# Attention and feed-forward block: two buffers for the spread inverses, ScalarE's queue for one head's moves, row block 0 landed in its own pass

### What does this kernel compute?

```python
xn = layernorm(x)                          # x: 1024 x 512
qkv = xn @ w_qkv.T                         # 8 groups of 4 query heads, 1 key and 1 value head, each 128 wide
scores = einsum('bskgd,btkd->bkgst', qh, kh) / sqrt(128)
probs = softmax(where(causal, scores, min))
attn = einsum('bkgst,btkd->bskgd', probs, vh)
s = attn.reshape(1, 1024, 4096) @ w_dense.T
h = relu(s0 * (xn @ sign(k0))) * 2         # sign: True is 1, False is -1
h = relu(s1 * (inh(h) @ sign(k1))) * 2     # inh: the last fifth of the inputs times -4
g = silu(s2 * (inh(h) @ sign(k2)))
out = x + s * g
```

### Which lines change?

There are two buffers for the spread inverses: even row blocks use `inv_rows`, odd ones a slot of `at_lo`, and the semaphore `inv_landed` is split by parity. The moves of head 3 in blocks 4 to 7 are issued from ScalarE's queue (`amove`). The landing of row block 0 leaves the end of the pass before (`land.8.0`, in the prologue too) and stands in its own pass (`land.0.0`). All orders of `body` and `last` are new; of them, the beginnings of ScalarE's and TensorE's lists are shown.

```diff
+LANDS = [1 if n < BY_DRAM else MOVES for n in range(BLOCKS)]
+LANDINGS = (sum(LANDS[0::2]), sum(LANDS[1::2]))
+
+ACT_HEADS = (3,)
...
-    act += hi(*values) + hi(("land", first, 0))
+    act += hi(*values)
...
-    pool = lo(*split) + [("zero_odd",)] \
-        + lo(("land", first, 0))
+    pool = lo(*split) + [("zero_odd",)]
...
 BODY = {
     "pe": """
-        scores.1.0 scores.1.1 unit.k.1.0 scores.1.2 scores.1.3 unit.k.1.1 scores.2.0 unit.k.1.2
-        scores.2.1 unit.k.1.3 scores.2.2 unit.q1.1.0 unit.q1.1.1 scores.2.3 scores.3.0 unit.q1.1.2
-        scores.3.1 unit.q1.1.3 unit.q3.1.0 unit.q3.1.1 scores.3.2 unit.q3.1.2 unit.q3.1.3
-        scores.3.3 weigh.0.0 unit.q0.1.0 unit.q0.1.1 unit.q0.1.2 unit.q0.1.3 unit.q2.1.0
-        unit.q2.1.1 unit.q2.1.2 unit.q2.1.3 weigh.1.0 unit.v.1.0 weigh.1.1 scores.4.0 unit.v.1.1
-        scores.4.1 unit.v.1.2 unit.v.1.3 dense.0.0 scores.4.2 scores.4.3 dense.0.1 dense.0.2
-        dense.0.3 weigh.2.0 weigh.2.1 weigh.2.2 scores.5.0 dense.1.0 scores.5.1 dense.1.1
-        dense.1.2 weigh.3.0 scores.5.2 scores.5.3 dense.1.3 weigh.3.1 weigh.3.2 weigh.3.3
...
+        unit.q2.1.0 scores.1.0 scores.1.1 unit.q2.1.1 scores.1.2 scores.1.3 unit.q2.1.2 scores.2.0
+        scores.2.1 unit.q2.1.3 scores.2.2 scores.2.3 unit.q0.1.0 unit.q0.1.1 scores.3.0
+        unit.q0.1.2 unit.q0.1.3 unit.q3.1.0 unit.q3.1.1 scores.3.1 scores.3.2 unit.q3.1.2
+        unit.q3.1.3 weigh.0.0 unit.k.1.0 unit.k.1.1 unit.k.1.2 scores.3.3 unit.k.1.3 unit.q1.1.0
+        unit.q1.1.1 unit.q1.1.2 unit.q1.1.3 unit.v.1.0 unit.v.1.1 unit.v.1.2 unit.v.1.3 scores.4.0
+        scores.4.1 vblocks.1 weigh.1.0 dense.0.0 scores.4.2 dense.0.1 scores.4.3 dense.0.2
+        dense.0.3 weigh.1.1 scores.5.0 weigh.2.0 unit.q0.0.0 scores.5.1 weigh.2.1 weigh.2.2
+        unit.q0.0.1 unit.q0.0.2 unit.q0.0.3 dense.1.0 scores.5.2 dense.1.1 dense.1.2 dense.1.3
+        scores.5.3 weigh.3.0 weigh.3.1 scores.6.0 weigh.3.2 weigh.3.3 unit.q3.0.0 scores.6.1
...
     "act": """
-        hi.split.wd0 hi.split.wd1 hi.split.wd2 exp.1.0 exp.1.1 exp.1.2 exp.1.3 exp.2.0 exp.2.1
-        hi.unit.k.1 hi.split.wd3 exp.2.2 exp.2.3 hi.unit.q1.1 exp.3.0 exp.3.1 hi.unit.q3.1 exp.3.2
-        hi.land.1.0 hi.land.1.1 exp.3.3 hi.weigh.0 hi.unit.q0.1 hi.split.q0 hi.split.q1
...
-        hi.weigh.7 hi.land.8.0
+        hi.split.wd0 hi.split.wd1 hi.split.wd2 exp.1.0 exp.1.1 exp.1.2 exp.1.3 exp.2.0
+        hi.unit.q2.1 exp.2.1 hi.split.wd3 exp.2.2 exp.2.3 hi.land.0.0 hi.unit.q0.1 hi.split.q0
+        exp.3.0 hi.unit.q3.1 exp.3.1 exp.3.2 hi.weigh.0 hi.unit.k.1 exp.3.3 hi.unit.q1.1
...
+        hi.split.v amove.4.0 exp.5.1 amove.4.1 hi.unit.q0.0 amove.4.2 hi.land.3.0 hi.land.3.1
+        hi.land.3.2 exp.5.2 hi.land.3.3 hi.weigh.2 amove.4.3 exp.5.3 exp.6.0 hi.land.4.0
...
+        def inv_row(i):
+
+            return at_lo[:, 1, :, :].bitcast(F32).rearrange("p h t -> p (h t)") if i % 2 else inv_rows[:, :]
...
-        inv_landed = sem("inv_landed")
+        inv_landed = [sem("inv_landed_even"), sem("inv_landed_odd")]
...
                         if kind != "prologue":
-                            sp.wait_ge(inv_landed, INV_LANDED0 + 16 * r.row_no(i - 2))
+                            sp.wait_ge(inv_landed[i % 2], INV_LANDED0 + r.inv_writes(i) - 16)
...
                             sp.sem_inc(inv_seen)
-                            sp.wait_ge(attn_scaled, r.row_no(i - 1))
-                        sp.dma_start(inv_rows[:, :], inv_d[i % 2, :, :].rearrange("p r -> (p r)")
-                                     .partition_broadcast(P)).then_inc(inv_landed, 16)
+                            if i % 2:
+                                sp.wait_ge(shared_done, r.shared_no(("dense", i - 2)) if i > 1 else r.shared0)
+                            else:
+                                sp.wait_ge(attn_scaled, r.row_no(i - 2))
+                        sp.dma_start(inv_row(i), inv_d[i % 2, :, :].rearrange("p r -> (p r)")
+                                     .partition_broadcast(P)).then_inc(inv_landed[i % 2], 16)
...
-                        for h in range(HEADS):
+                        for h in range(HEADS - len(ACT_HEADS)):
                             sp.dma_start(pt_lo[b * Q:(b + 1) * Q, slots, h * P:(h + 1) * P].bitcast(F32),
...
+                    if what == "amove":
+                        i, b = item
+                        act.wait_ge(flipped, r.flip_no(i, b))
+                        if b == 0:
+                            act.wait_ge(block_weighed, WEIGHED0 + PAIRS * g + LAND_AFTER[i])
+                        slots = slice(LAND_AT[i], LAND_AT[i] + i + 1)
+                        for h in ACT_HEADS:
+                            act.dma_start(pt_lo[b * Q:(b + 1) * Q, slots, h * P:(h + 1) * P].bitcast(F32),
+                                          prob_quadrants(i)[h * Q:(h + 1) * Q, :, b, :])\
+                               .then_inc(landed[i % 2], 16)
+                        continue
```

More of the change, by code:

```diff
@@ new lines @@
+        weigh.5.0 scores.7.1 unit.q2.0.1 unit.q2.0.2 weigh.5.1 scores.7.2 unit.q2.0.3 dense.3.0
+        scores.7.3 dense.3.1 weigh.5.2 dense.3.2 dense.3.3 unit.q1.0.0 weigh.5.3 unit.q1.0.1
+        weigh.5.4 unit.q1.0.2 weigh.5.5 weigh.6.6 unit.q1.0.3 weigh.6.5 weigh.6.4 weigh.6.3
+        unit.k.0.0 unit.k.0.1 weigh.6.2 unit.k.0.2 unit.k.0.3 dense.4.0 dense.4.1 dense.4.2
+        dense.4.3 weigh.6.1 unit.v.0.0 unit.v.0.1 scores.8.0 unit.v.0.2 unit.v.0.3 weigh.6.0
+        dense.5.0 scores.8.1 dense.5.1 dense.5.2 weigh.7.0 weigh.7.1 dense.5.3 weigh.7.2 weigh.7.3
@@ L187 @@
+        weigh.7.4 vblocks.0 scores.8.2 weigh.7.5 weigh.7.6 weigh.7.7 scores.8.3 dense.6.0
+        dense.6.1 dense.6.2 dense.6.3 dense.7.0 dense.7.1 dense.7.2 dense.7.3
     """,
     "act": """
-        hi.split.wd0 hi.split.wd1 hi.split.wd2 exp.1.0 exp.1.1 exp.1.2 exp.1.3 exp.2.0 exp.2.1
-        hi.unit.k.1 hi.split.wd3 exp.2.2 exp.2.3 hi.unit.q1.1 exp.3.0 exp.3.1 hi.unit.q3.1 exp.3.2
-        hi.land.1.0 hi.land.1.1 exp.3.3 hi.weigh.0 hi.unit.q0.1 hi.split.q0 hi.split.q1
-        hi.unit.q2.1 hi.split.q2 hi.split.q3 hi.split.k hi.land.2.0 hi.land.2.1 exp.4.0
@@ L193 @@
[L193 to L198, removed]
@@ new lines @@
+        hi.split.q1 hi.land.1.0 hi.land.1.1 hi.split.q2 hi.split.q3 exp.4.0 hi.vblocks.1 exp.4.1
+        hi.land.2.0 hi.land.2.1 exp.4.2 exp.4.3 hi.land.2.2 hi.split.k hi.weigh.1 exp.5.0
+        hi.split.v amove.4.0 exp.5.1 amove.4.1 hi.unit.q0.0 amove.4.2 hi.land.3.0 hi.land.3.1
+        hi.land.3.2 exp.5.2 hi.land.3.3 hi.weigh.2 amove.4.3 exp.5.3 exp.6.0 hi.land.4.0
+        hi.land.4.1 hi.land.4.2 hi.land.4.3 exp.6.1 hi.unit.q3.0 amove.5.0 amove.5.1 hi.land.4.4
+        amove.5.2 amove.5.3 exp.6.2 hi.weigh.3 exp.6.3 hi.land.5.0 hi.land.5.1 hi.land.5.2
@@ new lines @@
+        hi.land.5.3 exp.7.0 hi.land.5.4 amove.6.0 amove.6.1 amove.6.2 exp.7.1 hi.land.5.5
+        hi.unit.q2.0 amove.6.3 hi.weigh.4 exp.7.2 exp.7.3 hi.land.6.6 hi.land.6.5 hi.land.6.4
+        hi.land.6.3 hi.land.6.2 hi.unit.q1.0 hi.land.6.1 hi.land.6.0 hi.weigh.5 amove.7.0
+        amove.7.1 hi.unit.k.0 amove.7.2 amove.7.3 exp.8.0 hi.land.7.0 hi.land.7.1 hi.land.7.2
+        hi.land.7.3 hi.weigh.6 hi.land.7.4 hi.land.7.5 exp.8.1 hi.land.7.6 hi.land.7.7
+        hi.vblocks.0 exp.8.2 hi.weigh.7 exp.8.3
@@ L202 @@
     """,
     "dve": """
[L204 to L215, removed]
+        max.1.0 max.1.1 max.1.2 max.1.3 max.2.0 max.2.1 flip.1 lo.unit.q2.1 max.2.2 max.2.3
@@ new lines @@
+        inverse.1 max.3.0 flip.2 lo.unit.q0.1 max.3.1 max.3.2 mul.weigh.0 lo.unit.q3.1 inverse.2
+        max.3.3 lo.weigh.0 lo.unit.k.1 flip.3 lo.unit.q1.1 inverse.3 lo.unit.v.1 max.4.0 max.4.1
+        lo.vblocks.1 max.4.2 max.4.3 lo.dense.0 mul.weigh.1 max.5.0 flip.4.0 lo.weigh.1 max.5.1
+        flip.4.1 flip.4.2 flip.4.3 lo.unit.q0.0 max.5.2 mul.weigh.2 lo.dense.1 max.5.3 inverse.4
+        lo.weigh.2 max.6.0 flip.5.0 flip.5.1 max.6.1 flip.5.2 flip.5.3 mul.weigh.3 lo.unit.q3.0
+        max.6.2 max.6.3 inverse.5 lo.dense.2 lo.weigh.3 flip.6.0 max.7.0 flip.6.1 flip.6.2 max.7.1
@@ L216 @@
+        flip.6.3 mul.weigh.4 max.7.2 lo.unit.q2.0 lo.weigh.4 max.7.3 lo.dense.3 inverse.6 flip.7.0
+        flip.7.1 lo.land.6.4 mul.weigh.5 lo.unit.q1.0 lo.land.6.1 lo.weigh.5 flip.7.2 flip.7.3
+        lo.unit.k.0 inverse.7 lo.dense.4 max.8.0 lo.unit.v.0 mul.weigh.6 max.8.1 lo.land.7.1
+        lo.weigh.6 lo.land.7.4 lo.dense.5 lo.land.7.7 lo.vblocks.0 max.8.2 mul.weigh.7 max.8.3
+        lo.weigh.7 flip.8 lo.dense.6 inverse.8 lo.dense.7
     """,
     "pool": """
-        lo.split.wd0 lo.split.wd1 lo.split.wd2 lo.split.wd3 lo.land.1.0 lo.land.1.1 lo.split.q0
@@ L219 @@
[L219 to L223, removed]
+        lo.split.wd0 lo.split.wd1 lo.split.wd2 lo.split.wd3 lo.land.0.0 lo.split.q0 lo.split.q1
@@ L224 @@
+        lo.land.1.0 lo.land.1.1 lo.split.q2 lo.split.q3 lo.land.2.0 lo.land.2.1 lo.land.2.2
+        lo.split.k lo.split.v lo.land.3.0 lo.land.3.1 lo.land.3.2 lo.land.3.3 lo.land.4.0
```

(101 more changed lines are left out.)

88 lines of the change are left out of this document (21 added, 67 removed).

### What does the profiler show before the change?

The page is one execution under the profiler, slowest core; times in us unless marked ns, Lnnn a source line. Parts: engine busy times, 40 slices in busy tenths (PEclk is TensorE's granted clock), DMA queues, the critical chain, the costliest instruction groups (busy, mean ns, idle before and its releaser), DMA issues.

```text
span 941.5 us, 15708 instructions
## 1 busy us (share of the span) xinstructions
PE 905.5 (96%) x4272; PEld 761.8 (81%) x4272; DVE 664.4 (71%) x1163; ACT 509.4 (54%) x1077; POOL 464.4 (49%) x372
## 2 busy tenths in 40 slices
...
GB/s 211 114 181 212 101 144 83 223 187 136 122 109 268 136 122 124 184 207 133 134 112 253 154 114 125 155 236 139 140 104 231 175 112 125 132 153 129 99 171 112
DMA packets 204805, 143.58 MB, mean 152 GB/s; under 512 B 23152, under 2 KB 172144, under 8 KB 204784
## 3 DMA queue, kind: packets, MB, share of 16 engines
...
## 4 chain that ended last, share of the span: by engine, by line
issue 46%; PE 25%; POOL 25%; SPq 1%; DVE 1%; DMA 1%; ACT 1%; POOLq 0%; DVEq 0%
POOL pt_lo L753 17%; POOL w_lo L763 4%; PE ps_m L1094 3%; PE ps_m L1095 3%; PE ps_m L1096 3%; POOL wd_lo L763 3%; PE ps_m L1226 2%; PE ps_o L1094 2%; PE ps_s L1094 2%; PE ps_o L1096 2%; PE ps_o L1095 2%; PE ps_s L1095 2%; PE ps_s L1096 2%; SPq L683 1%; PE ps_s L1211 1%
## 5 line engine op out<-in xcount | busy, mean ns | idle before, releaser
L753 POOL TENSOR_TENSOR pt_lo<-pt_lo,pt_hi 128x512 fp32r<-128x512 f32 x248 | 328.1, 1347 | 397.3 <-ACT pt_hi L841 396.9
L934 DVE CUSTOM_DVE_ANT_0 ps_s<-ps_s,mask 128x32 f32<-128x32 f32 (+31 forms) x256 | 181.5, 714 | 118.9 <-PE ps_s L1096 115.5
L841 ACT ACTIVATE pt_hi<-pt_lo 128x512 fp32r<-128x512 f32 x288 | 169.8, 626 | 116.9 <-DMA pt_lo<-turned 65.5
L1094 PE MATMUL ps_m<-xn_hi,w_hi 128*128 128x512 f32 (+1 forms) x388 | 152.8, 394 | 0.4 <-DVE q_lo L1042 0.4
L1095 PE MATMUL ps_m<-xn_lo,w_hi 128*128 128x512 f32 (+1 forms) x388 | 151.3, 390 | 0.0
L1096 PE MATMUL ps_m<-xn_hi,w_lo 128*128 128x512 f32 (+1 forms) x388 | 151.1, 389 | 0.0
L1094 PE MATMUL ps_s<-k_hi,q_hi 128*128 128x480 f32 (+15 forms) x384 | 128.3, 334 | 9.4 <-ACT prob_odd L805 8.3
L1094 PE MATMUL ps_o<-pt_hi,v_hi 128*128 128x512 f32 x288 | 115.4, 401 | 15.2 <-POOL pt_lo L753 15.2
L1095 PE MATMUL ps_s<-k_lo,q_hi 128*128 128x480 f32 (+15 forms) x384 | 128.6, 335 | 0.0
L1096 PE MATMUL ps_s<-k_hi,q_lo 128*128 128x480 f32 (+15 forms) x384 | 128.2, 334 | 0.0
L805 ACT ACTIVATE prob_odd<-ps_s,small 128x160 f32<-128x160 f32 (+15 forms) x128 | 95.2, 747 | 51.8 <-DVE small L934 50.5
...
## 6 DMA issues: line engine op xcount, KB each, us to landing
...
pt_lo<-prob_odd SPq DMA_DIRECT2D x128, 128.0 KB, 2.4
pt_lo<-prob_even SPq DMA_DIRECT2D x128, 112.0 KB, 2.3
...
pt_lo<-prob_odd SPq DMA_DIRECT2D x128, 96.0 KB, 2.2
pt_lo<-prob_even SPq DMA_DIRECT2D x128, 80.0 KB, 2.2
...
```

The source lines that it names most:

```text
L753: pool.tensor_tensor(pt_lo[:, slot, :], pt_lo[:, slot, :].bitcast(F32), pt_hi[:, hi_slot, :], ALU.subtract).then_inc(land_lo, 1)
L841: act.activation(pt_hi[:, hi_slot, :], pt_lo[:, LAND_AT[i % BLOCKS] + j, :].bitcast(F32), ACT.Copy).then_inc(land_hi, 1)
L934: dve.tensor_tensor_reduce(out=scores, in0=scores, in1=mask[:, S - width(i % BLOCKS, tile):S], scale=-1.0, scalar=BIG, op0=ALU.add, op1=AL ...
L1094: pe.matmul(out, sta_hi, mov_hi, start=start, stop=False)
```

### What were the times without the change?

| | before |
|---|---|
| median of 3 runs (lowest to highest) | 938.74 us (937.18 to 940.08) |
| profiled execution, its time | 943.73 us |
| profiled execution, its span | 941.5 us |
| TensorE busy | 905.5 us (96%) |
| VectorE busy | 664.4 us (71%) |
| ScalarE busy | 509.4 us (54%) |
| GpSimd busy | 464.4 us (49%) |
| mean granted TensorE clock | 0.989 |

### Faster or slower?

Change in run time: -2.4%.

The changed kernel takes 915.84 us (median of 4 runs, 915.30 to 917.22), the kernel before beside it 937.96 us. The ratio is 0.9763, 95% interval 0.9742 to 0.9785: 22 us less.

The account below looks back on a forecast made before the run. TensorE was taken to set the time, busy 905.48 of 941.5 us, with only 9.4 us idle to gain in the steady loop. 938.7 - 7 - 2 - 2 = 927.7, so about 928.5 us, range 921 to 936.

Parts of the forecast that it names:

- the entry of the loop: Before the steady loop: TensorE's 8.30 us wait until 46.64 us for an exp of row block 1; 7 us saved.
- second wait: TensorE's 5.41 us wait at 88.32 us for block 3's landing; some 3 us of ready units go ahead, 2 us saved.
- I take 2 us in total: Steady loop: two inverse buffers and ScalarE's moves make landings earlier, exps later; 2 us saved of 9.4 us idle.
- The landing of block 0 taken out of the prologue: Prologue's end: ScalarE no longer sits 7.06 us for block 0's landing, goes on at about 37 us; 7 us saved.
- ScalarE's moves hold up the exps: Moves wait for flips, delaying TensorE's exps 2 us a group, 16 us over eight groups: about 946 us; slower given 0.05.

### Why was the prediction wrong?

I predicted 928.5 us, with 921 to 936 us as the range; it took 915.84 us. Of the 22 us gained I had forecast 7 at the entry of the loop, 2 at a second wait, and 2 for queue, buffer and orders. That makes 927.7 us; the step to 928.5 has no term behind it.

**The main cause.** The gain has two parts. Some 6 us are the entry: with the wait for block 0's landing put back, the changed kernel took 922.24 us, 6.4 us more. The other 16 us or so are new orders, in which TensorE works closer behind the landings, together with what these orders need to have the landings in time: in the whole changed kernel TensorE stood 6.4 us for landings of probabilities, with all moves on the sync queue 18.8 us, and 15.2 us in the kernel before. With all moves on the sync queue the changed kernel took 935.4 us (19.6 lost), with one buffer 935.6 us (19.8 lost), and with neither 955.8 us, which is 18 more than the kernel before. In passes 2 to 7 it is ScalarE's queue that counts: the six passes took 643.3 us before, 648.9 us with the new orders and all moves on the sync queue, 634.4 us with a quarter of the moves on ScalarE's queue, and 636.1 us so with one buffer. The buffer counts in the last pass, where it brings little over the kernel before (137.3 to 135.9 us) but saves the new order from 154.2 us.

**"I take 2 us in total", for two buffers, ScalarE's queue and the new orders: this step failed.** Passes 2 to the last became 10.3 us shorter (8.9 and 1.4). Less certain, as it mixes medians and traces: of the 22.1 us between the medians, 6.4 for the entry and these 10.3 leave some 5 us for the rest of pass 1, against the 2 us of the second wait. The step had two faults:

- It was bounded by 9.4 us, TensorE's idle time between 88 and 816 us. Of the 8.9 us in passes 2 to 7 only 3.8 were idle time, and 5.2 were booked as busy. A 512-column matmul counts as 0.39 us busy at the full clock while the next can start after 0.23 us, so a small stall leaves no idle time, and a slow clock leaves none either. In the profile of before TensorE worked at half clock behind three waits: for 3.4 us from 46.6, 6.1 us from 88.3 and 3.4 us from 200.2 us; half of their sum, some 6.4 us, is an estimate of what was lost in "busy" time. Only the last of the three lies in passes 2 to 7 and makes 1.7 us of the 5.2 that were hidden there; by this estimate the rest are small stalls.
- The parts were priced against the old orders, where they are worth little: the old orders with both, and with my places for ScalarE's moves, took 945.1 us. The new ones are built on them. A pass takes 105.7 us with a quarter of the moves on ScalarE's queue and 108.1 us without, since 16 issues hold the sync queue 10.5 us or more and 12 hold it 8.1 to 8.8; the last landing of a block comes 2.0 to 2.9 us earlier. And the last pass takes 154.2 us with one buffer, since there a read that waits for a multiply holds up the next block's moves behind it.

The Trainium skill, in "DMA: Bandwidth & Descriptors" under "Issuing engines are not separate DMA queues", says that issuing DMAs on several engines "will only save the time on the sequencer it takes to initiate the DMA, which is usually small relative to the DMA itself." The first half agrees: 1.8 to 2.4 us of issue time were saved per block, while a 128 KB move took 3.9 us to its landing instead of 2.4. The second does not hold here: on one queue such a move lands 2.4 us after its issue, but sixteen issued in a row take 10.6 us, and the issue sets the end.

**The landing of block 0 taken out of the prologue, 7 us: right.** With ScalarE's wait for that landing put back, the changed kernel took 6.4 us more; the wait for the exp came back with 6.9 us. Moved alone in the old orders it brought 4 us (933.7 us), with an interval that takes in no change.

**The second wait, 5.41 us at 88 us, 2 us: not settled.** It is gone, but it was also gone, with no wait above 2.1 us for a landing, in the profiles of two kernels with the old orders (block 0's landing moved, and the entry wait filled with transposes). The one profile that showed it lies 5.8 us above its kernel's median; a wait read once is a sample.

**That ScalarE's moves hold up the exps and the kernel takes 946 us: not so in the changed kernel,** whose ScalarE is 56% busy and whose profile shows no wait of TensorE for an exp. Where ScalarE's moves were placed by hand in the old orders, with the second buffer, the kernel did take 945.1 us; the trace puts the largest wait on the second buffer's read, 72.0 us, and no run parts the two.

**The clock.** After 8.3 us without work the granted clock was 0.51 (1.2 GHz) from 43 to 50 us; with the wait filled by transposes it stayed at 1.00 (2.4 GHz). The Trainium skill, "TensorE: Matmul & The Clock Gate", section "What's actually happening", says that throttled is the default and activity releases it; the traces agree. I had priced waits at their length only. In the profiled executions the mean clock rose from 0.989 to 0.997. It is not what made the kernel faster as a whole: with all moves on the sync queue it was 0.996, and that execution took 936.96 us. Nor did filling the entry wait alone move the median (937.4 us over ten runs).

**Left open:** how the gain splits between orders, buffer and queue. It has no single answer, as each is worth something else without the others. Whether the new orders, with one read of the last pass put behind the moves, do as well with one buffer is open too.
